# Listed orders for the work behind the attention, with layer 3 of batches 0 and 1 put mostly behind the last expert block

## The edit

The positions are replaced by one written list of steps for each engine, which each engine walks through (dn is `down` and `keep_y`, rw the rows' transposes, gu the load of a block's matrices, res the results, rl the sorted rows, fr the fetch of a batch, sc the scatter, ta and tb the phase tables). Behind `dn.45` in TensorE's list stand the steps from h on of batches 0 and 1, and the steps of batches 2 and 3 stand pairwise, step by step. All `down` products use bank 6, each after the copy of the one before; layer 3 uses bank 4 (weights, batches 1 and 3) and bank 7 (batches 0 and 2). Some helpers are split so that their parts can be placed apart (`tables_arg`, `tables`, `route` into `route` and `shares`, `slots` into `slots` and `owners`). No arithmetic is changed.

```diff
N_GU = 3
-ROWS_AT = 16
-
-TURN_AT = {max(BLK * g + 4 * c - 2, 0): NCH * g + c for g in range(NGR) for c in range(NCH) if g or c}
-L3_AT = {("um", -1): 9, ("ft", -1): 14, ("uv", -1): 16, ("pj", -1): 17}
-for _b in range(B):
-    _at = (33, 37, 53, 57)[_b]
-    for _i, _s in enumerate(("comb", "st6", "n6", "c_im", "c_re", "c_sum", "var7", "mul7")
-                            + (("h0", "h1", "h2", "h3") if _b < 2 else ("h",)) + ("proj", "var8", "mul8")):
-        L3_AT[_s, _b] = _at + _i
-N_POS = max(L3_AT.values()) + 1
-L3 = sorted(L3_AT, key=lambda sb: (L3_AT[sb], sb[1]))
-
...
 TURN_IN = {}
-for _s, _b in L3:
-    if _s in USES_BANK:
-        _bank = 6 if _b == 3 else 7
-        TURN_IN[_s, _b] = (_bank, 1 + sum(v[0] == _bank for v in TURN_IN.values()))
-LN3_ORDER = [(s, b) for s, b in L3 if s in ("c_sum", "proj")]
+for _bk, _of in ((4, (-1, 1, 3)), (7, (0, 2))):
+    _s = [(s, b) for b in _of for s in (("um", "ft", "uv", "pj") if b < 0 else L3_STEPS[b])]
+    TURN_IN.update({sb: (_bk, i + 1) for i, sb in enumerate(_s)})
+L3_SQ = {sb: i + 1 for i, sb in enumerate(sb for sb in BACK_ACT if sb[0] in ("c_sum", "proj"))}
+L3_G = {sb: i + 1 for i, sb in enumerate(sb for sb in BACK_DVE if sb[0] in ("c_im", "c_re"))}
+L3_RS = {({"var7": "c_sum", "var8": "proj"}[sb[0]], sb[1]): i + 1
+         for i, sb in enumerate(sb for sb in BACK_POOL if sb[0] in ("var7", "var8"))}
 
...
-            sorted_rows(0)
             for n in range(N_GU):
                 matrices(n)
-            sp.wait_ge(S["at_pv"], 2 * NT * NU)
+            sorted_rows(0)
+
+            sp.wait_ge(S["at_pv"], 2 * NT * NG * 3)
             sp.dma_start(iota, iota_d).then_inc(S["ld_i"], 16)
-            for n in range(N_BLK + 1):
-                if n + N_GU < N_BLK:
-                    matrices(n + N_GU)
-                if n == ROWS_AT:
-                    sorted_rows(1)
-                g, j = (n - 1) // BLK, (n - 1) % BLK
-                if n and (j % 4 == 3 or j == BLK - 1):
-                    results(g, j // 4)
-            for b in range(B):
-                bk, n = TURN_IN["mul8", b]
-                sp.wait_ge(l3_free[bk], n)
-                sp.dma_start(out_d[:, b, :], Y[b]).then_inc(out_dma, 16)
+            for step, n in BACK_SP:
+                if step == "gu":
+                    matrices(n)
+                elif step == "rl":
+                    sorted_rows(n)
+                elif step == "res":
+                    results(n // NCH, n % NCH)
+                elif step == "out":
+                    bk, turn_ = TURN_IN["mul8", n]
+                    sp.wait_ge(l3_free[bk], turn_)
+                    sp.dma_start(out_d[:, n, :], Y[n]).then_inc(out_dma, 16)
...
-                if n >= 2:
-                    pe.wait_ge(S["mo_ys"], n - 1)
+                if n:
+                    pe.wait_ge(S["mo_ys"], n)
                 for m, (c0, cn) in enumerate(MT):
                     w = dn[0:cn, bass.ds(e * 3 + m, 1), :].rearrange("p o i -> p (o i)")
-                    mm = pe.matmul(bank[4 + 2 * (n % 2)][:, 0:128], hT[0:cn, n % 2, m * 128:(m + 1) * 128], w, start=(m == 0),
+                    mm = pe.matmul(bank[6][:, 0:128], hT[0:cn, n % 2, m * 128:(m + 1) * 128], w, start=(m == 0),
                                    stop=(m == 2))
...
-                if n == 1:
-
-                    if bk == 7:
-                        pe.wait_ge(S["dp_got"], NGR)
-                    else:
-                        pe.wait_ge(S["mo_ys"], N_BLK)
-                else:
+                if bk == 7 and n == 1:
+
+                    pe.wait_ge(S["dp_got"], NGR)
+                elif n > 1:
                     pe.wait_ge(l3_free[bk], n - 1)
...
-            for i in range(N_POS):
-                if i < N_BLK:
-                    up(i)
-                if 1 <= i < N_BLK + 1:
-                    down(i - 1)
-                if i in TURN_AT:
-                    turn_rows(TURN_AT[i])
-                if i == 2:
-                    turn_x5(B - 1)
-                if i == 3:
-                    logits(B - 1)
-                if i == 7:
-                    count(1)
-                for step, b in L3:
-                    if L3_AT[step, b] == i:
-                        layer3(step, b)
+            for step, n in BACK_PE:
+                if step == "up":
+                    up(n)
+                elif step == "dn":
+                    down(n)
...
+                else:
+                    layer3(*of_weights(step, n))
...
-            for i in range(N_POS):
-                if i == 0:
-                    norm_rows(5, B - 1)
-                    tables_arg()
-                if i == 5:
-                    for b in (2, 3):
-                        rows_so_far(b)
-                if i == 8:
-                    for b in (2, 3):
-                        sort_rows(b)
-                if i == 9:
-                    tables()
-                if i in (BLK + 3, N_BLK + 3):
-                    for b in (2 * (i // N_BLK), 2 * (i // N_BLK) + 1):
-                        fetch_rows(b)
-                for step, b in L3:
-                    if L3_AT[step, b] == i:
-                        layer3(step, b)
+            for step, n in BACK_POOL:
+                if step == "pw5":
+                    norm_rows(5, n)
+                elif step == "ta":
+                    tables_arg(n)
+                elif step == "tb":
+                    tables(n)
+                elif step == "sf":
+                    rows_so_far(n)
+                elif step == "sc":
+                    sort_rows(n)
+                elif step == "fr":
+                    fetch_rows(n)
+                else:
+                    layer3(step, n)
...
                             route(b)
+                            shares(b)
                         if u == 12 and i == 5:
                             slots(0)
+                            owners(0)
...
-                dve.tensor_copy(ys[c % 2][:, j % 4 * 128:(j % 4 + 1) * 128], bank[4 + 2 * (n % 2)][:, 0:128]).then_inc(S["mo_ys"], 1)
+                dve.tensor_copy(ys[c % 2][:, j % 4 * 128:(j % 4 + 1) * 128], bank[6][:, 0:128]).then_inc(S["mo_ys"], 1)
...
-            for i in range(N_POS):
-                if i < N_BLK:
-                    gated(i)
-                if 1 <= i < N_BLK + 1:
-                    keep_y(i - 1)
-                if i in TURN_AT:
-                    keep_rows(TURN_AT[i])
-                if i == 0:
-                    residual(B - 1)
-                if i == 1:
-                    scale_rows(5, B - 1)
-                if i == 4:
-                    route_scores(B - 1)
-                if i == 5:
-                    route(B - 1)
-                if i == 8:
-                    slots(1)
-                if i == 9:
+            for step, n in BACK_DVE:
+                if step == "up":
+                    gated(n)
+                elif step == "dn":
+                    keep_y(n)
...
+                elif step == "sh":
+                    shares(n)
+                elif step == "sl":
+                    slots(n)
+                elif step == "of":
+                    owners(n)
+                elif step == "lsc":
                     last_scales()
-                if 9 <= i < 14:
-                    last_weights(i - 9)
-                for step, b in L3:
-                    if L3_AT[step, b] == i:
-                        layer3(step, b)
+                elif step == "lw":
+                    last_weights(n)
+                else:
+                    layer3(*of_weights(step, n))
...
```

More of the change, by code:

```diff
@@ L90 @@
 N_GU = 3
-ROWS_AT = 16
-TURN_AT = {max(BLK * g + 4 * c - 2, 0): NCH * g + c for g in range(NGR) for c in range(NCH) if g or c}
-L3_AT = {("um", -1): 9, ("ft", -1): 14, ("uv", -1): 16, ("pj", -1): 17}
-for _b in range(B):
-    _at = (33, 37, 53, 57)[_b]
-    for _i, _s in enumerate(("comb", "st6", "n6", "c_im", "c_re", "c_sum", "var7", "mul7")
-                            + (("h0", "h1", "h2", "h3") if _b < 2 else ("h",)) + ("proj", "var8", "mul8")):
-        L3_AT[_s, _b] = _at + _i
-N_POS = max(L3_AT.values()) + 1
-L3 = sorted(L3_AT, key=lambda sb: (L3_AT[sb], sb[1]))
-USES_BANK = ("um", "ft", "uv", "pj", "n6", "c_sum", "var7", "mul7", "h0", "h1", "h2", "h3", "proj", "var8", "mul8")
-TURN_IN = {}
-for _s, _b in L3:
-    if _s in USES_BANK:
-        _bank = 6 if _b == 3 else 7
-        TURN_IN[_s, _b] = (_bank, 1 + sum(v[0] == _bank for v in TURN_IN.values()))
-LN3_ORDER = [(s, b) for s, b in L3 if s in ("c_sum", "proj")]
+BACK_SP = steps(
[4 rows of a table added]
+)
+BACK_PE = steps(
[9 rows of a table added]
+)
+BACK_ACT = steps(
[5 rows of a table added]
+)
+BACK_POOL = steps(
+    "sf.2 ta.0 pw5.3 ta.1 ta.2 sf.3 sc.2 sc.3 tb.0 tb.1 fr.0 fr.1 st6.0 st6.1 var7.0 var7.1 fr.2 fr.3 st6.2 "
+    "var8.0 var8.1 st6.3 var7.2 var7.3 var8.2 var8.3 "
+)
+BACK_DVE = steps(
[10 rows of a table added]
+)
+L3_STEPS = [("n6", "c_sum", "var7", "mul7") + h + ("proj", "var8", "mul8")
```

(141 more changed lines are left out.)

## What the kernel has to compute

```python
# layer 2, feed-forward: mixture of experts, 8 experts, 2 per token, inner size 344
probs = softmax(xf @ router_w); w, idx = top_k(probs, 2); w = w / (sum(w) + 1e-6)
for e in range(8):
    h = silu(xf @ w_gate[e]) * (xf @ w_up[e])
    out = out + combine[:, e:e + 1] * (h @ w_down[e])
# layer 3, attention part: a decaying complex filter along the 512 tokens (two scans here)
y = (ifft(fft(filt) * fft(x)) + last_conv * progression * phazor) * gate;  y = y.real
# layer 3, feed-forward: ternary weights and a low-rank term, hidden 512
h = bitlinear(x, w_fc) + gate * (x @ v.T @ fast_b.T @ u.T)
out = bitlinear(relu(h) ** 2, w_proj)
```

## The kernel as it stood

| what | value |
|---|---|
| time, median of three | 647.19 us |
| time of the profiled execution, and its span | 651.82 us, 650.0 us |
| busy over the span: TensorE, VectorE, ScalarE, GpSimd | 79%, 65%, 48%, 25% |
| first and last gate/up product of the experts (start) | 391.2 us, 546.8 us |
| TensorE busy from 560 to 580, 580 to 600 us | 8.16 us, 4.44 us |
| 16 fetches of group 1 on GpSimd, mean of one, and idle between two | 0.95 us, 0.30 us |

### Its profile

How to read it: one execution, slowest core, us unless ns; L and a number is a source line. 1 busy time by engine, 2 the same in 40 slices (tenths; PEclk the granted TensorE clock), 3 DMA queues, 4 the chain that set the end, 5 groups by cost and what they waited for, 6 DMA issues and landing times. The chain is left out here.

```text
span 650.0 us, 9119 instructions
## 1 busy us (share of the span) xinstructions
PE 515.6 (79%) x3106; PEld 261.6 (40%) x3106; DVE 422.5 (65%) x792; ACT 313.7 (48%) x542; POOL 162.0 (25%) x313
## 2 busy tenths in 40 slices
PE   6998967777799999798978879787997578712783
PEld 2543422332222232222312329776997456301441
DVE  3459897987978988889889224693346662226620
ACT  3689867744568877667757753211121122100220
POOL 5430000170000110011011635479172100551010
PEclk9999979899779999989979978799898789965777
DMA  8600000085143300000000145467585230110000
GB/s 304 190 8 1 0 0 1 18 110 67 24 77 56 51 2 4 2 2 2 3 3 2 38 140 155 120 188 233 164 229 149 65 83 17 57 52 0 0 17 16
DMA packets 42740, 43.04 MB, mean 66 GB/s; under 512 B 5240, under 2 KB 39608, under 8 KB 42440
## 3 DMA queue, kind: packets, MB, share of 16 engines
q1 hardware_dynamic: 39496, 36.68, 21.6%
q0 software_dynamic: 3200, 5.78, 3.8%
HBM read 26.58 MB, written 9.18 MB: 55 GB/s over the span
## 5 line engine op out<-in xcount | busy, mean ns | idle before, releaser
L1492 DVE TENSOR_REDUCE mx<-two 128x2 f32<-128x1024 f32 x128 | 152.5, 1218 | 29.8 <-PE two L592 29.6
L975 ACT ACTIVATE tiles<-bank 128x512 f32<-128x512 f32 x256 | 141.3, 596 | 56.9 <-PE bank L621 56.0
L633 PE MATMUL bank<-tiles,VA 128*32 128x256 f32 x1024 | 87.5, 416 | 0.1
L738 PE MATMUL two<-KS,gu 128*128 128x128 f32 x552 | 76.6, 294 | 8.9 <-issue 5.9
L738 PEld LDWEIGHTS two<-KS,gu 128*128 128x128 f32 x552 | 70.9, 197 | 13.0 <-issue 13.0
L1321 DVE TENSOR_TENSOR tiles<-tiles 128x512 f32<-128x512 f32 (+2 forms) x88 | 57.6, 686 | 22.1 <-ACT tiles L1017 14.1
L990 ACT ACTIVATE sgs<-two 128x384 f32<-128x384 f32 x46 | 22.5, 491 | 84.6 <-PE two L738 84.3
L1321 DVE TENSOR_TENSOR hT<-sgs,two 128x384 f32<-128x384 f32 x46 | 25.3, 551 | 58.0 <-PE two L738 50.3
L621 PE MATMUL bank<-QS,KS 51*128 51x512 bf16 x128 | 46.9, 411 | 4.6 <-ACT tiles L975 4.6
L621 PE MATMUL bank<-tiles 51*128 51x512 bf16 x128 | 45.4, 416 | 6.3 <-ACT tiles L975 5.3
L1061 POOL TENSOR_SCALAR mp<-mx 128x16 bf16<-128x16 f32 x16 | 4.1, 257 | 179.5 <-DVE mx L1492 155.3
(11 more groups left out here) (365 smaller groups left out, 837.0 us busy)
## 6 DMA issues: line engine op xcount, KB each, us to landing
gu<-in_gu SPq DMA_DIRECT2D x46, 344.0 KB, 3.6
tiles<-tiles SPq DMA_DIRECT2D x48, 64.0 KB
xs<-fcT SPq DMA_DIRECT2D x10, 256.0 KB, 4.2
QS<-xs SPq DMA_DIRECT2D x7, 256.0 KB, 4.0
dn<-in_dn SPq DMA_DIRECT2D x1, 1536.0 KB, 10.2
QS<-tiles SPq DMA_DIRECT2D x24, 64.0 KB
KS<-tiles POOLq DMA_DIRECT2D x24, 64.0 KB, 7.8
ys<-tiles SPq DMA_DIRECT2D x6, 256.0 KB, 2.5
```

What stands on the lines that cost most here:

```text
L633: mm = pe.matmul(bank[6][32 * j:32 * j + 32, q0:q0 + L // 2], VA[b][:, c:c + 32], PT[kt % 2][j][:, q0:q0 + L // 2], start=(kt == 0 and hal ...
L738: mm = pe.matmul(bank[2 * (n % 2) + s][0:cn, m * 128:(m + 1) * 128], gu[:, n % N_GU, s, c0:c0 + cn], x, start=True, stop=True)
L975: act.activation(PT[(i // 4) % 2][i % 4], bank[4 + i % 2][:, :], ACT.Exp, scale=float(HD) ** -0.5).then_inc(S["at_p"], 1)
L1492: dve.reduce_max(dst, two[i % 2][:, :, :], AX.X).then_inc(S["at_max"], 1)
```

## Forecast, written ahead of the run

TensorE was taken to bound the expert blocks until layer 3 mixes in, then the last block's results and GpSimd's fetches. 647 - 10 (end of fetches) - 10 (tail) = 627 us, range 614 to 641.

## On the chip

Change in run time: -8.3%.

The kernel after takes 591.81 us (median of four runs, 591.25 to 596.77) where the kernel before took 646.66 us in the same comparison: the ratio is 0.9166, with a 95% interval of 0.9099 to 0.9232. It is 55 us faster. 627 us was forecast, with a range of 614 to 641. Medians, here and in the experiments, are of the fast runs alone, those within 1.5% of the fastest of their kernel; left out are two of six with the old tail (614.10 and 615.45 us) and one of seven of the kernel before in each of the two later comparisons (655.63 and 658.98 us).

What follows compares the result with a forecast made beforehand.

Steps and rivals of the forecast that it cites:

- The direction: Whole kernel: faster by over 1% at chance 0.88, within 1% at 0.08, slower by over 1% at 0.04.
- the tail: After the last fetch: batches 2 and 3 stepped in pairs, so batch 3 no longer waits for batch 2's projection; 10 us.
- 10 us off the end of the fetches: Block loop: TensorE work and some VectorE waits leave it, so GpSimd's last fetch, at 578.6 us before, ends 10 us earlier.
- some 12 us of TensorE leave the loop, and with them some of VectorE's in-order waits: Block loop: batch 0's h and projection work and two h steps of batch 1 move out, some 12 us; waits unsized.
- The estimate of 54 us from the last fetch to the last multiply: Tail: with batches 2 and 3 paired, this stretch should take about 54 us instead of 64.
- The leftover: Behind the last block: h steps and projections of batches 0 and 1, some 20 us of TensorE, moved under GpSimd's fetches.
- The way to a slower kernel: Leftover doesn't fit under the fetches, delaying batch 3's VectorE steps, and down products stall: 655 us; slower by over 1%: 0.04.
- The other half of that way: Block loop: down products sharing a single bank stall each of 46 blocks by 0.3 us.

## Review

### Why the prediction was wrong

**The direction and the tail held, the block loop was sized at a fifth.** The forecast was 647 - 10 - 10 = 627 us: 10 us off the end of the fetches, and 10 us in the tail. Measured was 591.8 us. The end of the last fetch moved from 578.6 to 531.5 us, by 47 us.

**The main cause of the gain** is that TensorE no longer stands still, and no longer runs slowly, in the block loop, above all where layer 3 of batches 0 and 1 runs in it. Between the first fetch of group 0 and the last down product the loop took 83.6 us before and 51.5 us after. With only these steps put back at their old positions the stretch took 80.8 us, and the kernel 624.95 us instead of 591.8. The 32 us are three things (n6 is the transpose of a batch's normalized rows, c_sum the centring product behind the filter):

- about 16 us of waits (TensorE idle for 17.6 us before, 1.8 us after; 13.5 us before, 0.9 us after of them ahead of n6 and c_sum). In the old order n6 and c_sum stood on TensorE at the same position as the VectorE steps that feed them, and VectorE reached those steps only behind its product of the same position's block, which needs TensorE's `up` and ScalarE's SiLU. TensorE waited 1.4 to 5.5 us each time, with the next blocks' products queued behind. The lists leave one to three blocks between the two sides.
- about 6 us of clock. The twelve records of an `up` take 1.49 us at full clock. Behind such waits the granted clock fell (0.50 from 511.5 to 515.2 us, 0.92 in the mean over the stretch before, 1.00 after), and one group took 2.11 us, with the old positions put back another 2.65 us.
- about 10 us of moved work, the h products, projections and layer norm products that now run while GpSimd fetches.

TensorE's timeline in the kernel before (L455 is n6 of batch 0, L798 and L799 its c_sum), and then in the kernel after (L488, L828 and L829):

```profile
497.37 0.63 PE L455 MATMUL bank<-wa,tiles 128*128 128x128 f32 x4 [3.08 <-DVE tiles L1326]
497.83 2.11 PE L738 MATMUL two<-KS,gu 128*128 128x128 f32 x12
...
511.57 2.04 PE L798 MATMUL bank<-tiles,made 128*128 128x512 f32 x2 [5.50 <-DVE tiles L1321]
513.41 1.91 PE L799 MATMUL bank<-xF,made 128*128 128x512 f32 x2
```

```profile
481.06 0.60 PE L488 MATMUL bank<-wa,tiles 128*128 128x128 f32 x4
...
493.75 1.02 PE L828 MATMUL bank<-tiles,made 128*128 128x512 f32 x2
494.61 1.02 PE L829 MATMUL bank<-xF,made 128*128 128x512 f32 x2
```

With the VectorE steps brought forward, and the same layer 3 work left on TensorE in the loop, the stretch took 65.3 us instead of 80.8, and the kernel 613.3 us, which separates the first two from the third: TensorE's busy time was 60.1 us, 6 us below the 66.0 of before, and 10.4 us above the 49.7 of after.

The Trainium skill, "PSUM — Partial Sum Buffer", section "Engine vs sequencer instructions", says that the queues of ScalarE, VectorE and GpSimd are strict FIFO and that matmuls start in program order. The traces agree: no expert product passed the waiting n6 or c_sum in the 5.5 us that it waited.

**The step that failed: "some 12 us of TensorE leave the loop, and with them some of VectorE's in-order waits".** The moved work was about right (10 us; one h step of batch 1, not two, had run ahead of the last down product). The waits were named, but got no number of their own, and the sum took 10 us for work and waits together. The profile before had them. The window from 500 to 520 us showed 6.9 us of idle TensorE and a clock of 0.78, and idle time and clock over the whole 83.6 us come to 22 us beside the moved work.

**A term was missing: the first 23 blocks.** Nothing was forecast for them, and they gave 12.7 us, with another 4.0 us from an earlier first product. With the front of the loop alone put back as before the kernel took 607.51 us, and the stretch from the first up product to the first fetch of group 0 took 79.4 us, against 67.4 after and 80.1 before. The sizes are rough: in the five profiles with the listed order of these blocks the stretch took 66.5 to 72.0 us. Of the 4.0 us, 3 are a wait of the first product for its matrices, whose loads stood behind the sorted rows in the queue, and the first two blocks then took 5.25 us for 24 records, where 24 take 2.82 us at full clock (kernel before, TensorE):

```profile
391.25 5.25 PE L738 MATMUL two<-KS,gu 128*128 128x128 f32 x24 [2.98 <-DMA gu<-in_gu]
```

Three queues blocked further on. ScalarE stood for 4.45 us at the phase tables, whose arguments GpSimd had not finished, with the next SiLU behind it. GpSimd's scatter of group 1 began at 423.5 us, because its chain (logits, ranks, counts, slots) was spread over positions 3 to 8; it begins at 408.0 us now. And the load queue stood at the sorted rows until that scatter was done, so that the matrices behind them came late. In the kernel before (timeline of the load queue, then of TensorE):

```profile
434.71 7.33 SPq L394 DMA_DIRECT2D gu<-in_gu  x4
445.96 0.92 SPq L383 DMA_DIRECT2D KS<-xs  x2
446.92 2.16 SPq L383 DMA_DIRECT2D QS<-xs  x4
449.12 0.72 SPq L398 DMA_DIRECT2D ys<-y_st  x1
450.61 8.11 SPq L394 DMA_DIRECT2D gu<-in_gu  x4
```

```profile
449.63 0.83 PE L752 MATMUL bank<-dn,hT 128*128 x6
455.10 2.90 PE L738 MATMUL two<-KS,gu 128*128 128x128 f32 x12 [4.63 <-issue]
```

No matrix load is issued between 442 and 450.6 us, TensorE idles for 4.63 us, and the next block runs at half clock (2.90 us for twelve records, granted clock 0.50). The profile names no releaser for this wait; that the three matrix buffers had run dry is read from the load queue. With the front put back alone, TensorE idled for 4.32 us behind a like gap in the loads. The three were not undone one by one, so their shares within the 12.7 us stay open.

**The tail was right, and slightly small.** Stepping batches 2 and 3 in pairs was put at 10 us. The stretch from the last fetch to the end went from 71.4 to 58.6 us, and with the old tail alone put back it took 74.0 us and the kernel 604.2. The estimate of 54 us from the last fetch to the last multiply measured 51.

**The leftover fits under the fetches.** The way to a slower kernel was that 20 us of batches 0 and 1 don't fit there. From the last down record to the last fetch's end TensorE was busy for 20.2 of 25.4 us after and 11.5 of 23.7 before, so the stretch grew by 1.7 us for 8.7 us more work. The other half of that way, 0.3 us of stall per block from the single bank for `down` (a guess without a row behind it), 14 us in all, didn't come either: over the whole block loop the profile puts 1.4 us of TensorE's waits down to the copy out of the bank, and all its idle time in the 51.5 us from the first fetch to the last down product is 1.8 us.

The three parts undone one at a time (layer 3 of batches 0 and 1, the front of the loop, the tail) cost 33.1, 15.7 and 12.4 us, in sum 61 us for a gain of 55. Single times of those kernels scatter over 9, 9 and 8 us, and each puts back a late part for another to collide with; which of the two makes the 6 us was not tried.

### What to carry to other kernels

Count a busy engine's idle time and its slower products over the whole stage that a reordering touches, and price both; here the moved work was 10 of 32 us. When engines run fixed in-order lists, let the step that takes a value stand one to three blocks behind the step that makes it, on every engine and in the load queue too. And put work of low priority where the critical engine has to wait for something else anyway, here under 16 fetches by GpSimd.

### What the runs showed of the hardware

A short wait of TensorE can cost more than itself. With layer 3 of batches 0 and 1 at its old positions, behind a wait of 2.78 us TensorE's next twelve records took 2.28 us, and in the kernel before behind one of 4.63 us 2.90 us, against 1.49 us at full clock; c_sum of batch 0 took 2.04 + 1.91 us behind its wait in the kernel before and in the kernel after 1.02 + 1.02 us without one. The length of the wait alone doesn't decide it: with batches 0 and 1 brought forward in the loop, the twelve records behind a wait of 3.18 us took 1.49 us, and over that stretch the granted clock stayed at 1.00. What else does was not tried.

The Trainium skill, "TensorE: Matmul & The Clock Gate", section "Loop structure matters more than you think", says that whether the matmuls stay at the full clock is settled by the loop nest; here the order of steps across engines settled it, at a granted clock of 0.92 against 1.00 over the same blocks.
